# Cross-attention keys and values formed in the first scan loop instead of beside the attention

**Profiler page.** How to read it: one execution, slowest core, us unless ns; L and a number is a source line. 1 busy time by engine, 2 the same in 40 slices (tenths; PEclk the granted TensorE clock), 3 DMA queues, 4 the chain that set the end, 5 groups by cost and what they waited for, 6 DMA issues and landing times.

```text
span 2126.1 us, 43681 instructions
## 1 busy us (share of the span) xinstructions
PE 1785.8 (84%) x12838; PEld 1083.5 (51%) x12838; DVE 1556.4 (73%) x4779; ACT 956.1 (45%) x3219; POOL 363.2 (17%) x302
## 2 busy tenths in 40 slices
PE   6667999999989986846558878988999999985995
PEld 2113454455545543623335555555666666654884
DVE  5997999699779964468856777774566666652776
ACT  3553566366536632225535544543455544531221
POOL 1660455055315520000000000000000000020111
PEclk9889999999999996568859988789999999997998
DMA  4221121122112201038000000000000000013320
GB/s 188 65 67 41 33 64 42 46 55 59 30 32 62 64 13 70 0 129 179 0 0 1 1 0 0 0 1 6 6 6 6 5 6 5 1 35 124 108 79 9
DMA packets 46539, 87.31 MB, mean 41 GB/s; under 512 B 8206, under 2 KB 24463, under 8 KB 43728
## 3 DMA queue, kind: packets, MB, share of 16 engines
q1 hardware_dynamic: 44592, 81.73, 13.4%
q0 software_dynamic: 1824, 4.21, 0.6%
HBM read 70.15 MB, written 14.46 MB: 40 GB/s over the span
## 4 chain that ended last, share of the span: by engine, by line
PE 62%; DVE 21%; issue 8%; ACT 6%; DMA 1%; DVEq 1%; SPq 1%; ACTq 0%; POOL 0%; POOLq 0%
PE gbank L1738 26%; PE ybank L1823 9%; PE cbank L1798 8%; PE ybank L1738 4%; DVE scan_out L1177 3%; PE cbank L2106 3%; ACT gbank L692 2%; PE cbank L2014 2%; PE ybank L2095 2%; PE cbank L1807 2%; PE cbank L1791 2%; PE gbank L2030 1%; DVE a_e L1420 1%; PE ybank L2002 1%; DVE hs L1368 1%
## 5 line engine op out<-in xcount | busy, mean ns | idle before, releaser
L1709 POOL TENSOR_TENSOR dbx<-um,bc 128x512 f32<-128x512 f32 x256 | 324.9, 1269 | 437.2 <-DVEq L1093 202.2
L1823 PE MATMUL ybank<-scan_out,ident 128*128 128x512 f32 x512 | 306.1, 683 | 40.9 <-DVE scan_out L1185 40.2
L1177 DVE TENSOR_TENSOR_SCAN scan_out<-gbank,dbx 128x260 f32<-128x260 f32 x512 | 327.1, 678 | 3.2 <-POOL dbx L1709 1.3
L692 ACT ACTIVATE gbank<-ee,a_coef 128x256 f32<-128x256 f32 x512 | 244.4, 477 | 71.0 <-DVE scan_out L1177 52.2
L1798 PEld LDWEIGHTS cbank<-gs,a_part 128*128 128x128 bf16 x5120 | 162.9, 98 | 220.9 <-DVE gs L1161 159.5
L1798 PE MATMUL cbank<-gs,a_part 128*128 128x8 f16 x5120 | 200.5, 168 | 29.2 <-DVE gs L1161 26.9
L1721 POOL DMA_INDIRECT moved<-x_row,r_desti x16 | 15.9, 996 | 1151.6 <-issue 1125.0
L1185 DVE TENSOR_TENSOR scan_out<-scan_out,bc 128x512 f32<-128x512 f32 x256 | 174.8, 683 | 2.3
L707 ACT ACTIVATE s_cur<-cbank 128x16 f32<-128x16 f32 x256 | 46.9, 183 | 212.5 <-PE cbank L1798 212.5
L1823 PEld LDWEIGHTS ybank<-scan_out,ident 128*128 128x128 f32 x512 | 79.6, 196 | 111.2 <-DVE scan_out L1185 107.8
L843 ACT ACTIVATE x_e<-ybank,x_nm 128x256 f32<-128x256 f32 x256 | 117.5, 479 | 18.8 <-DVE x_nm L1406 12.2
(11 more groups left out here) (291 smaller groups left out, 3466.8 us busy)
## 6 DMA issues: line engine op xcount, KB each, us to landing
bc<-bcd SPq DMA_DIRECT2D x64, 512.0 KB, 4.8
w<-in_w SPq DMA_DIRECT2D x11, 1024.0 KB, 5.0
moved<-empty SPq DMA_DIRECT2D x1, 8995.0 KB, 45.8
m_xs<-moved SPq DMA_DIRECT2D x11, 257.0 KB, 2.9
xTc<-in_xT SPq DMA_DIRECT2D x4, 512.0 KB, 4.6
ctxT<-in_ctxT SPq DMA_DIRECT2D x1, 2048.0 KB, 13.7
xtk<-in_x_tok SPq DMA_DIRECT2D x4, 512.0 KB, 9.8
x_row<-x2c SPq DMA_DIRECT2D x32, 64.0 KB, 2.1
```

The costliest lines, as they stand in the source:

```text
L692: act.activation(abar[h][:, :, 1:], btc(ee[:, u % 4, :])[:, 4 * h:4 * h + 4, :], ACT.Identity, scale=a_coef[:, bass.ds(j, 1)], bias=1.0).t ...
L1177: dve.tensor_tensor_scan(hh[:, u % 2, q].rearrange("p b t -> p (b t)"), abar[h][:, :, :].rearrange("p b t -> p (b t)"), dbx[:, u % 2, q].r ...
L1709: pool.tensor_tensor(dbx[:, u % 2, :, 1:], btc(um[:, u % 4, :]), btc(bc[:, u // 4, 0, :]), ALU.mult).then_inc(drive_done, 1)
L1823: pe.matmul(ybank[u % 4][:, :], ident[:, :], hc[:, u % 2, :], start=False, stop=True, skip_group_check=True).then_inc(hc_used, 1)
```

**Old kernel.**

| | us |
|---|---|
| median of 3 runs | 2123.62 |
| profiled execution | 2127.94 (span 2126.1) |
| TensorE matmul busy | 1785.8 (84%) |
| VectorE busy | 1556.4 (73%) |
| ScalarE busy | 956.1 (45%) |
| GpSimd busy | 363.2 (17%) |
| HBM read / written | 70.15 MB / 14.46 MB |

**Reference program.**

```python
# recurrence: keys and values are both the context
r = decay * r + kt * vt
retained = (qt * r).reshape(B, D)
...
# cross-attention, 16 heads of 64
xn = _layernorm(x, ln_gamma, ln_beta)
q = (xn @ w_q).reshape(B, SQ, NUM_HEADS, DIM_HEAD)
kv = context @ w_kv
k, v = jnp.split(kv, 2, axis=-1)
...
scores = jnp.einsum('bqhd,bkhd->bhqk', q * SCALE, k)
attn = jax.nn.softmax(scores, axis=-1)
out = jnp.einsum('bhqk,bhkd->bqhd', attn, v).reshape(B, SQ, INNER)
out = out @ w_out + b_out
```

**Change tried.** The weights of keys and values (`w_kv`) are loaded at the start into a work area that is idle in the first chunk. In the first scan loop TensorE forms one group of 512 columns of keys or values per step (eight groups, one batch, per eight steps) in the two `cbank` banks; ScalarE copies each to one of four slots, and SyncE stores it to DRAM (`kv_d`). VectorE forms the context sums of the batch before in place, in two pieces per eight steps; the last batch's come after the loop. TensorE's first loop is unrolled. In cross-attention the groups and their copies are gone; two buffers of keys and values (`x_kT`, `x_v`) are read back by batch.

```diff
+        w_kv = work4[:, :, :].rearrange("p (k a) c -> p k (a c)", k=KD)
+        kvs = x2c[:, :, :, :].rearrange("p c (o j) d -> p (c o) (j d)", o=2)
...
-        X_MID = {0: ("k", 0), 1: ("k", 2), 2: ("k", 3), 3: ("q", 0), 4: ("q", 2), 5: ("v", 0), 6: ("v", 2)}
-        X_LATE = {0: ("k", 1), 2: "xt", 3: ("q", 1), 4: ("q", 3), 5: ("v", 1), 6: ("v", 3)}
+        X_MID = {3: ("q", 0), 4: ("q", 2)}
+        X_LATE = {2: "xt", 3: ("q", 1), 4: ("q", 3)}
...
+        kv_d = nc.dram_tensor("kv_d", [B, P, 8, 512], F32, kind="Internal").ap()
...
+            sp.dma_start(w_kv, dr["w_xkv"]).then_inc(in_ctx, 16)
...
+                    def store_kv(i, groups):
+                        for g in groups:
+                            sp.wait_ge(kv_taken, 8 * i + g + 3)
+                            sp.dma_start(kv_d[bass.ds(i, 1), :, g, :].rearrange("o p c -> p (o c)"), kvs[:, g % 4, :])\
+                              .then_inc(kv_stored[g % 4], 16)
...
                     with sp.Fori(1, NS // 2) as i:
-                        load_rows(i)
+                        load_row(i, 0)
+                        if s == 0:
+                            store_kv(i - 1, range(4, 8))
+                        load_row(i, 1)
+                        if s == 0:
+                            store_kv(i, range(4))
...
+            def load_kv(slot, index):
+                both = kv_d[bass.ds(index, 1)].rearrange("o p g c -> p (o g) c")
+                sp.dma_start(x_kT[:, slot].rearrange("p (g a) c -> p g (a c)", a=2), both[:, 0:4, :]).then_inc(x_kv[slot], 16)
+                sp.dma_start(x_v[:, slot].rearrange("p h (g c) -> p (h g) c", c=512), both[:, 4:8, :]).then_inc(x_kv[slot], 16)
...
+                def keep_kv(i, g):
+
+                    act.wait_ge(kv_stored[g % 4], 16 * (2 * i + g // 4 + 1))
+                    act.wait_ge(kv_full, 8 * i + g + 1)
+                    act.sem_inc(scan_seen, 1)
+                    act.activation(kvs[:, g % 4, :], cbank[g % 2][:, :], ACT.Copy).then_inc(kv_taken, 1)
...
+            def context_sum(b, k):
+
+                c = bass.ds(b * S, S)
+                link(dve.tensor_tensor(spare[:, 512:512 + S], ctxT[:, k, c], ctxT[:, k, c], ALU.mult))
+                link(dve.tensor_tensor_scan(ctxT[:, k, c], col("decay", k).to_broadcast([P, S]), spare[:, 512:512 + S], 0.0,
+                                            ALU.mult, ALU.add))
...
+                        if s == 0 and not first and u in (3, 6):
+                            dve.wait_ge(kv_full, 8 * i)
+                            context_sum(i - 1, u // 6)
...
                     if s == 0:
-                        context_sum()
+                        dve.wait_ge(kv_full, 8 * B)
+                        for k in range(KD):
+                            context_sum(B - 1, k)
...
+                def kv_group(i, g):
+
+                    pe.wait_ge(kv_taken, 8 * i + g + 1)
+                    bank = cbank[g % 2]
+                    if g < 4:
+                        for a in range(2):
+                            c = (2 * g + a) * P
+                            ins = product(bank[:, a * S:(a + 1) * S],
+                                          [(w_kv[:, k, c:c + P], ctxT[:, k, bass.ds(i * S, S)]) for k in range(KD)])
+                    else:
+                        h, c = (g - 4) // 2, XI + g % 2 * 512
+                        ins = product(bank[:, :], [(ctxT[:, k, bass.ds(i * S + h * P, P)], w_kv[:, k, c:c + 512]) for k in range(KD)])
+                    ins.then_inc(kv_full, 1)
...
                         if s and not (last and u == 7):
                             chain_step(j + 1, u + 1, not (last and u == 6))
+                        if s == 0 and not (last and u == 7):
+                            kv_group(i + (u + 1) // 8, (u + 1) % 8)
                         pe.wait_ge(hc_ready, 64 * s + j + 6)
                         pe.matmul(ybank[u % 4][:, :], ident[:, :], hc[:, u % 2, :], start=False, stop=True,
...
-            for key in [("k", m) for m in range(4)] + ["xt"] + [(name, m) for name in "qv" for m in range(4)]:
+            for key in ["xt"] + [("q", m) for m in range(4)]:
                 x_project(b0, key)
```

More of the change, by code:

```diff
@@ L214, in build_program @@
         a_parts = [fsb(f"a_part{j}", [P, KD, D], BF16) for j in range(3)]
-        kv = work4[:, :, :].rearrange("p (k a) c -> p k (a c)", k=KD)
+        w_kv = work4[:, :, :].rearrange("p (k a) c -> p k (a c)", k=KD)
         ret = work4[:, 0, :].rearrange("p (k c) -> p k c", k=KD)
@@ L245, in build_program @@
         pf = fsb("pf", [P, TC, KD * B])
+        spare = pf[:, :, :].rearrange("p t c -> p (t c)")
+        kvs = x2c[:, :, :, :].rearrange("p c (o j) d -> p (c o) (j d)", o=2)
         front.close()
-        cT = sb("cT", [P, KD, S])
         w_qk = sb("w_qk", [P, KD, 2 * D])
@@ L255, in build_program @@
         w_xq = sb("w_xq", [P, KD, XI])
-        w_xkv = sb("w_xkv", [P, KD, 2 * XI])
+        x_kT = sb("x_kT", [P, 2, NP, S])
+        x_v = sb("x_v", [P, 2, 2, XI])
         w_o2 = sb("w_o2", [P, NP, D])
@@ L291, in build_program @@
         x_b = work(lambda w: dict(xn=w("x_xn", [P, 2, D]), xnT=w("x_xnT", [P, KD, S]),
-                                  qT=w("x_qT", [P, 2, NP, S]), kT=w("x_kT", [P, 2, NP, S]), v=w("x_v", [P, 2, 2, XI]),
+                                  qT=w("x_qT", [P, 2, NP, S]),
                                   nm=w("x_nm", [P, NH, 2]), sm=w("x_sm", [P, NH, 2]), rr=w("x_rr", [P, NH, 2]),
@@ L311, in build_program @@
         in_ctx = sem("in_ctx")
+        kv_full = sem("kv_full")
+        kv_taken = sem("kv_taken")
+        kv_stored = [sem(f"kv_stored{j}") for j in range(4)]
         in_xT = [sem(f"in_xT{j}") for j in range(2)]
@@ L392, in build_program @@
         x_xnT = sem("x_xnT")
-        x_ctx = sem("x_ctx")
+        x_kv = [sem(f"x_kv{j}") for j in range(2)]
         x_max = sem("x_max")
@@ L510, in build_program @@
         plan_x = Plan(b_full, b_free, plan_a.end, staged_x(
-            [(key, 0, 7) for key in [("k", m) for m in range(4)] + ["xt"] + [("q", m) for m in range(4)]
-             + [("v", m) for m in range(4)]] + first_scores,
+            [(key, 0, 7) for key in ["xt"] + [("q", m) for m in range(4)]] + first_scores,
             attention_uses({p: [(key, 1, 7)] for p, key in X_MID.items()},
@@ L560, in _, with load_row @@
                     src = dr["bcd"][s].rearrange("(a n) t -> n a t", a=2)
[L562 to L569, removed]
+                    def load_row(i, u):
+                        sp.wait_ge(hc_ready, 4 * (NS * s + 2 * i + u) + 1)
+                        sp.dma_start(bc[:, u], src[bass.ds(2 * i + u, 1)].broadcast_to([P, 2, CC]))\
+                          .then_inc(bc_loaded[u], 16)
+                    def store_kv(i, groups):
[3 more added lines that the diff above has]
+                              .then_inc(kv_stored[g % 4], 16)
+                    for u in range(2):
+                        load_row(0, u)
+                    if s == 0:
+                        store_kv(0, range(4))
                 if s >= 2:
@@ L573, in _ @@
                     with sp.Fori(1, NS // 2) as i:
-                        load_rows(i)
+                        load_row(i, 0)
+                        if s == 0:
+                            store_kv(i - 1, range(4, 8))
+                        load_row(i, 1)
+                        if s == 0:
+                            store_kv(i, range(4))
+                    if s == 0:
+                        store_kv(B - 1, range(4, 8))
             sp.wait_ge(p_ready, NCH)
@@ L583, in _ @@
             sp.wait_ge(front_done, 1)
-            for dst, name in ((w_qk, "w_qk"), (w_v, "w_v"), (w_o1, "w_o1"), (w_xq, "w_xq"), (w_xkv, "w_xkv"), (w_o2, "w_o2")):
+            for dst, name in ((w_qk, "w_qk"), (w_v, "w_v"), (w_o1, "w_o1"), (w_xq, "w_xq"), (w_o2, "w_o2")):
                 sp.dma_start(dst[:, :, :], dr[name]).then_inc(in_b2, 16)
@@ L591, in _, with next_kv @@
                              allow_slow_non_contiguous=True).then_inc(in_b3, 16)
[L592 to L598, removed]
+            def load_kv(slot, index):
+                both = kv_d[bass.ds(index, 1)].rearrange("o p g c -> p (o g) c")
+                sp.dma_start(x_kT[:, slot].rearrange("p (g a) c -> p g (a c)", a=2), both[:, 0:4, :]).then_inc(x_kv[slot], 16)
+                sp.dma_start(x_v[:, slot].rearrange("p h (g c) -> p (h g) c", c=512), both[:, 4:8, :]).then_inc(x_kv[slot], 16)
+            def next_kv(b):
+                plan_x.wait_full(sp, ("o", NP // 2 - 1), b)
+                load_kv(b.slot, b.index + 2)
+            for j in range(4):
+                sp.wait_ge(kv_stored[j], 16 * (2 * B + 1))
+            for j in range(2):
+                load_kv(j, j)
             sp.wait_ge(counted, 2)
@@ L602, in _ @@
                          .broadcast_to([P, ROOM, D + 1])).then_inc(emptied, 16)
[L603 to L606, removed]
+            next_kv(Batch(0))
+            with sp.Fori(0, B // 2 - 2) as j:
```

(69 more changed lines are left out.)

**Estimate beforehand.** TensorE was taken to bound cross-attention and, after the change, the first loop, with VectorE's work and waits showing in cross-attention. 2123.6 - 81 + 53 - 9 = 2087 us, stated as 2085, range 2055 to 2113 us 8 times in 10.

**After the run.** The kernel now needs 1.3% less time.

The changed kernel takes 2095.04 us (median of 5 runs, 2091.97 to 2105.51) against 2124.26 us for the kernel before on the same chip: ratio 0.9865, 95% interval 0.9839 to 0.9891, so 29 us less. A second session gave 2093.26 us against 2126.12 us, ratio 0.9865 (0.9827 to 0.9903).

A forecast was written before the change was run, and what follows sets the result against it.

The forecast's parts named there:

- First loop: First scan loop: 64 steps limited by TensorE take 176 us instead of 122 to 124, a cost of 53 us.
- The step: One pass of the first scan loop: one group and one output product on TensorE, about 2.75 us instead of 1.92.
- Context sums: End of the first scan loop: sums leave it, TensorE's next input products run beside them, so 9 us come back.
- Cross-attention: Cross-attention without key and value groups: 10 us less in each of seven batches and 11 us more saved, 81 us.
- The 11 us ahead of the first scores: Start of cross-attention: batch 0's groups no longer stand ahead of the first scores, saving 11 us.
- A batch: One batch of cross-attention: expected at 46 us instead of 56.2, with VectorE's work and waits now showing.
- The rival: First scan loop: in-order waits of TensorE, ScalarE and VectorE add up, 3.5 us a step, 102 us more; slower 0.06.
- Its other half: Cross-attention falls to its chain through VectorE, giving back only 60 us; whole kernel then 2155 us; slower 0.06.
- ScalarE's copies and the stores: First scan loop: these were claimed to fit under TensorE's time of about 2.75 us a step.

**Why the prediction was right, and where its terms were off.**

**Main cause.** The kernel got 29 us faster (2124.26 to 2095.04 us) because forming the keys and values was moved out of a stage that TensorE bounds, where that was worth 65 to 72 us, into the first scan loop, where TensorE had too little room and it cost 35 to 42 us. With the moved part added to the first loop alone, and cross-attention left as it was, the kernel took 2167.27 us against 2125.2 us, 42 us more (35 us in the trace); the difference to the full change is what cross-attention gave. The prediction of 2085 us had this balance, with 81 us on one side and 44 us on the other. Both sides were put too high, and the errors partly cancelled: that the time came out only 10 us above is in part luck.

**First loop: predicted 53 us more, measured 39.** The step took TensorE to be the limit, at 2.75 us per step, estimated from pieces of 1.91 and 1.05 us in other stages. In the loop it streams without a gap: 1.72 us for a group and 0.86 us for the output product, 2.58 us, which is 11 us less over 64 steps; the loop before was also 3 to 5 us longer than assumed. The loop grew from 127.1 to 166.5 us. That TensorE becomes the limit was right; whether VectorE stays clear of it was not looked at. With the groups cut to one light bf16 matmul the loop was still 155.1 us; with the context sums moved behind the loop as well it was 134.5 us. So VectorE with the pieces of the context sums lies only 11 us below TensorE in this loop. With full groups the pieces are free: the loop took 167.6 us both with them and with the sums in one piece behind it.

**Context sums: predicted 9 us back, measured 8.6, of which 3.9 were lost again.** From the end of the loop's output products to the end of the input products behind them, 25.9 us became 17.3 us, as the sums no longer stand between. But the three TensorE pieces that follow took 14.1 us instead of 10.2 us, as the granted clock fell to 0.50 there; in the kernel before, it fell during the wait for the sums and was back at 1.00 ahead of these pieces. This was not foreseen. The net cost of the front is then 39.4 - 8.6 + 3.9 = 34.7 us; up to the loads of self-attention's weights the two traces have 35.4 and 37.4 us.

**Cross-attention: predicted 81 us, measured 65 to 72.** The 11 us ahead of the first scores came as forecast (from self-attention's last transposition to the first scores 40.6 us became 29.7 us). A batch was forecast at 46 us and took 49.2 us in one profile and 47.8 us in the other, from 56.2 us. TensorE's own work fell as counted, to 41.3 us a batch (206.4 us in 239.1 us at the 47.8 us pace). What was undersized is the wait for VectorE's chain: the removed groups had stood beside pairs of heads 0 to 2, 5 and 6, the remaining projections stand in pairs 1 to 4, and in the others TensorE has little to do but wait for VectorE's normalisation, maxima, copies and the layernorms. In one batch the chain ran through VectorE for 21.6 us. Taking some 0.8 us per pair from VectorE (8 instead of 512 columns normalised per head: its busy time there fell from 1.14 to 0.37 us a pair) brought a batch to 44.5 us and the kernel to 2072.98 us. The share that the clock has (0.96 and 0.98 in the two profiles, 0.99 with the short normalisation, 1.00 before) was not separated from the waits, as TensorE's idle time and its clock moved together.

**Where the removed work went.** Eight groups of 1.91 us in seven batches and 10.9 us ahead of the first scores are 118 us of TensorE's time taken from cross-attention, and 65 to 72 us of that showed as a gain. The other 46 to 53 us went into waits and a lower clock. Shortening VectorE's normalisation brought 22 to 29 us back, so about half of them is shown to hang on VectorE; how the rest divides between the remaining chain through VectorE and the clock stays open. Of the gain, 35 us were paid in the first loop and behind it, and 29 to 33 us were left by the medians.

**The rival** that the in-order waits of the first loop add up to 3.5 us a step did not come: TensorE was busy 162.00 of 162.00 us there. Its other half, that cross-attention falls to its chain through VectorE and gives back only 60 us, was nearer to the measured 65 to 72 us than the 81 us of the forecast. ScalarE's copies and the stores stayed under TensorE's time in the loop, as forecast: with light groups and the sums behind the loop, copies and stores still in it, the loop was 134.5 us against 127.1 us.

**What to carry to other kernels.**

Moving work off the bounding engine's stage pays only by the distance to the next engine, on both sides: count what is left on every engine where the work leaves, pair by pair rather than as a mean, and the room where it arrives. Here 118 us of TensorE's work moved brought some 30 us. For the cost of streamed matmuls take a stretch of the trace in which like products stand back to back. The trace of the kernel before has one, in the projections between its first two loops: four 512-column float32 products in 3.43 us, 0.86 us each, as then measured in the loop.

**What the hardware showed that was not expected.**

A context scan of 256 columns took 0.69 us behind the loop and mostly 1.64 us in it. Where GpSimd's product starts just ahead of it, the scan ends half a microsecond after that product; where it starts after the scan, the scan is not longer. From the timeline of the kernel with the light groups, which has both (start, length, engine, what):

```profile
180.59 0.69 DVE L1157 TENSOR_TENSOR_SCAN ctxT<-cols,pf 128x256 f32<-128x256 f32 x1
180.94 1.39 POOL L1738 TENSOR_TENSOR dbx<-um,bc 128x512 f32<-128x512 f32 x1 [1.31 <-DMA bc<-bcd]
...
187.25 1.38 POOL L1738 TENSOR_TENSOR dbx<-um,bc 128x512 f32<-128x512 f32 x1 [0.66 <-DVE scan_out L1219]
187.54 1.64 DVE L1157 TENSOR_TENSOR_SCAN ctxT<-cols,pf 128x256 f32<-128x256 f32 x1
```

The scans of the recurrence over time, which read one operand from PSUM, kept 0.68 us beside GpSimd. The Trainium skill, page "SBUF — State Buffer", section "Who interferes with whom", says that a VectorE instruction with two SBUF inputs contends with a GpSimd instruction that reads SBUF, that the port pair the two engines share is an exclusive lock, and that the order of issue decides who blocks. The trace agrees: 1.64 us against 0.69 us, by the order of the two starts. No run took GpSimd's products away, so this is read from the trace and not tested. In the changed kernel it cost nothing, since TensorE set the loop.

The granted clock of TensorE was 1.00 (2.4 GHz) throughout the gapless first loop of the changed kernel and in the 17 us of products behind it. Behind the first wait, of 0.9 us, it fell, to 0.50 (1.2 GHz) from 230 to 234 us, and was still at 0.54 from 234 to 238 us, in which TensorE was busy throughout. In the kernel before, a fall to 0.50 lay in the wait for the context sums (182 to 186 us, TensorE busy 1.25 of 4 us), and with the sums put back behind the changed loop it lay in that wait again (0.53 from 222 to 226 us). So taking the wait away moved the fall onto the products behind it, which cost 3.9 us.
